# An AdaLN attention block with a top-1 LoRA FFN: the loop over head groups written out, and the modulation vectors summed over row blocks on VectorE

## The chip, the core and the metric

The kernel runs on one core of one Trainium2 chip. The metric is the device time of one execution in microseconds. Engines are called PE (TensorE), DVE (VectorE), ACT (ScalarE), POOL (GpSimd) and SP (SyncE, which here issues every DMA). PEld is TensorE's loading of weights.

## What is computed

One transformer block on 1024 tokens of 512 features, in fp32: two adaptive layer norms whose shift, scale and gate come from a small conditioning vector, causal attention with 32 query heads over 8 key and value heads, and a dense layer with a routed low-rank term.

```python
mod = (_silu(c) @ wmod).reshape(1, 6, 1, -1)          # c: 1x512, wmod: 512 x 3072
sa, ca, ga, sb, cb, gb = (mod[:, n] for n in range(6))
ga = (2 * (ga >= 0) - 1) * jnp.maximum(jnp.abs(ga), 0.25)   # gb likewise
h = _layernorm(x) * (1 + ca) + sa                     # x: 1 x 1024 x 512
x = x + ga * attn(h, wq, wk, wv, wo)                  # 32 heads of 128, 8 KV heads, rotary, causal softmax
h = _layernorm(x) * (1 + cb) + sb
x = x + gb * ffn(h, W, b, A, B, gate_w, gate_b)       # dense layer plus the LoRA rank that the router picks
```

## The kernel before

Work is laid out over 128 partitions, `T = 1024` tokens in eight tiles, `D = 512` features in `KC = 4` row blocks of 128. Products that need fp32 accuracy are taken as three fast ones: each operand is split into a high part (a copy by ACT) and a low part (the rest, by DVE), and high x high, high x low and low x high are added up in PSUM. Each of the five engines has a program of its own, written by hand in its order; semaphores count the steps, and `Numbers` works out ahead which count each wait needs.

Attention goes over eight groups, each with one key and value head and four query heads (`R = 4`). For a head `h`, `front(h)` takes the scores of row tiles 0 to 3 and ends with the second half of the weighted sum of the head before (`weighted(hb, 1)`, L582), and `back(h)` takes the scores of row tiles 4 to 7, the transposes of the softmax rows (`transposes`, L558, into two PSUM buffers), the first half of the weighted sum, and, as `fillers` says, projections in between: the query of the next head (`project`, L597), and for the last head the next group's key and value too. On ACT, `transposed_hi` (L861) copies each transposed block and DVE's `transposed_lo` (L1139) takes its rest, which sets a transpose buffer free. `masked` (L1127, DVE) adds the mask to scores and finds the row maximum, ACT takes the exponential (L853), DVE the reciprocal of the row sum (L1132), POOL the scaling (L1475).

Group 0 is written out, up to `front(3)`. Then a loop (`Fori`, seven turns) runs on every engine: `back(3)` of the group before, then `front` and `back` of heads 0 to 2 and `front(3)` of the next. Inside, the counts to wait for are `base + turn * per`, in registers. After it comes a tail with the last head and the FFN.

The modulation. `silu` (128 x 4) holds silu(c), one column per row block. `mod_w` is a view of `y` with four row blocks of `wmod`; SP fills it four times. At the start the columns of `sa` and `ca` come in by row blocks, between the tiles of `x`; TensorE multiplies `silu[:, 3, k:k+1]` with them over four row blocks, fp32, two passes of TensorE a product (L698). ACT copies the two rows to `vt` behind the fourth normalised tile (L987), TensorE turns them into columns (`modulation("first")`, L626), DVE puts them into `modc` (L1213), and ACT's scaling of the normalised, transposed tiles starts from that (L1000). In head 0 of group 0, `fillers` places `sb`, `cb`, `second` and the gates: `modulation` (L635) multiplies over four row blocks, for the gates with silu spread over 128 columns in `vt` (L1241), so that the gate appears on all partitions; DVE's `take_modulation` (L1210, L1218 to L1222) takes the results. `a_taken` sets the accumulator free, and the projection of query half (1, 1) stands behind the gates, in the bank of the first.

DVE's queue at these places: `front(0)` ends with `value_lo` (L1147); `back(0)` goes on with `masked(0, 4)`, sb, the remainders of tiles 0 and 1, `masked(0, 5)`, a reciprocal and cb. Later in it come `masked(0, 7)`, the remainders of tile 5, the low part of the next query half, a reciprocal, and the gates.

Of the kernel before, what the change touches and what calls it, by code (L numbers as in the profile page):

```python
# [22 lines left out]
P = 128  # L23
T = 1024
NT = T // P
D = 512
KC = D // P
HEADS, KV_HEADS, HD = 32, 8, 128
GROUPS = KV_HEADS
R = HEADS // KV_HEADS  # L30
# [236 lines left out]
def adaln_block(nc, x, wq, wk, wv, wo, ffn_w, ffn_b, ffn_a, ffn_bb, gate_w, gate_b, c, wmod, out):  # L267
# [6 lines left out]
    with ExitStack() as ctx:  # L274
# [19 lines left out]
        trig = sb("trig", [P, 2, T])  # L294
        mask = sb("mask", [P, T])
        ident = sb("ident", [P, P])
        stage = sb("stage", [P, 2, D])
        qc = sb("qc", [P, 2, HALF])
        qr = sb("qr", [P, 2, HALF])
# [49 lines left out]
        f_tmt, f_tmhi, f_tmlo, f_full = (sem(n) for n in ("f_tmt", "f_tmhi", "f_tmlo", "f_full"))  # L349
        f_gated, f_bias, f_y, f_out, stored = (sem(n) for n in ("f_gated", "f_bias", "f_y", "f_out", "stored"))  # L350
        b_in = sem("b_in")


        def row(i, n=None):
# [106 lines left out]
        def _(sp):  # L461
# [43 lines left out]
            sp.dma_start(y[:], x[0].rearrange("(t p) d -> p t d", p=P)).then_inc(y_in, 16)  # L505
            for what in W_GROUP[3:]:
                load(what, g0)
            with sp.Fori(0, GROUPS - 1) as turn:
                at = Group(1, turn)
                for what in W_NEXT:  # L510
                    load(what, at)
                for what in W_GROUP:
                    load(what, at)
# [19 lines left out]
        def _(pe):  # L533
# [83 lines left out]
            def modulation(m, at):  # L617


                name = ("mod", m)  # L620
                bank_free(name, at, 0)
                acc = ACC[:, N.slot("a", name, at), :]
                if m in ("first", "second"):
                    pe.wait_ge(a_taken, N.value("a", name, at) - 1)
                    for n in range(2 * KC):
                        mm = nc.tensor.matmul(acc[:, n:n + 1], vt[0:1, n * P:(n + 1) * P], ident[0:1, 0:1],  # L626
                                              start=True, stop=True)
                else:
                    chunk, arrived = {"sb": (0, 0), "cb": (1, 0), "ga": (0, 1), "gb": (1, 2)}[m]
                    pe.wait_ge(mod_in[arrived], 32)  # L630
                    gate = m in ("ga", "gb")
                    if gate:
                        pe.wait_ge(silu_done, 2)
                    for k in range(KC):
                        mm = nc.tensor.matmul(acc if gate else acc[0:1, :],  # L635
                                              vt[:, k * P:(k + 1) * P] if gate else silu[:, 3, k:k + 1],
                                              mod_w[:, k, chunk * D:(chunk + 1) * D], start=(k == 0), stop=(k == KC - 1))
                mm.then_inc(a_full, 1)

            def value_transposes(half, at):  # L640
# [50 lines left out]


            g0 = Group(0)
            pe.wait_ge(silu_done, 1)
            for k in range(KC):
                pe.wait_ge(mod_in[k], 16)
                for n, m in enumerate(("sa", "ca")):
                    mm = nc.tensor.matmul(ACC[0:1, N.slot("a", ("mod", m), g0), :], silu[:, 3, k:k + 1],  # L698
                                          mod_w[:, k, n * D:(n + 1) * D], start=(k == 0), stop=(k == KC - 1))
                    if k == KC - 1:  # L700
                        mm.then_inc(a_full, 1)

            pe.wait_ge(ident_in, 16)
            for half in range(2):
                for k in range(KC):
                    if k == 0:
                        pe.wait_ge(xn_done, 4 * (half + 1))
                    if half:
                        pe.wait_ge(h_done, k + 1)
                    for t in range(4):  # L710
                        mm = nc.tensor.transpose(S[:, k, t * P:(t + 1) * P],
                                                 x_tile(4 * half + t)[:, k * P:(k + 1) * P], ident[:])
                    mm.then_inc(xt_full, 1)
                    if half == 0 and k == 1:
                        modulation("first", g0)
            pe.wait_ge(h_done, KC)
            project(("k", 0), g0)
# [8 lines left out]
                front(h, g0)  # L726
                back(h, g0)
            front(R - 1, g0)
            with pe.Fori(0, GROUPS - 1) as turn:
                at = Group(1, turn)  # L730
                back(R - 1, Group(0, turn))
                for h in range(R - 1):
                    front(h, at)
                    back(h, at)
                front(R - 1, at)
# [113 lines left out]
        def _(act):  # L849
# [167 lines left out]
                front(h, g0)  # L1017
                back(h, g0)
            front(R - 1, g0)
            with act.Fori(0, GROUPS - 1) as turn:  # L1020
                at = Group(1, turn)
                back(R - 1, Group(0, turn))
                for h in range(R - 1):
                    front(h, at)
                    back(h, at)
                front(R - 1, at)
# [80 lines left out]
        def _(dve):  # L1107
# [117 lines left out]
            def fill(h, place, at, jobs=slice(None), back=0):  # L1225

                for what, which, ahead in fillers(h, place, at.g == back)[jobs]:
                    ahead -= back
                    if what in "qk":
                        times_cos((what, which), at, ahead)  # L1230
                    elif what == "v":
                        copy_values(which, at, ahead)
                    elif what == "wo":
                        add_output(which, at, ahead)
                    else:
                        take_modulation(which, at)
                        if which == "second":

                            dve.wait_ge(tab_in, 32)
                            for k in range(KC):  # L1240
                                ins = nc.vector.tensor_scalar(vt[:, k * P:(k + 1) * P], mask[:, 0:P],  # L1241
                                                              silu[:, 3, k:k + 1], None, ALU.add)
                            ins.then_inc(silu_done, 1)

            def front(h, at):
                hb, ahead = before(h, at)
                masked(h, 0, at)
                masked(h, 1, at)
                if h or not at.first:
                    fill(hb, 5, at, slice(-1, None), -ahead)  # L1250
                fill(h, 1, at)
                masked(h, 2, at)
                if h or not at.first:
                    transposed_lo(hb, 7, at, ahead)
                masked(h, 3, at)
                for i in range(3):
                    inverse(h, i, at)
                if h or not at.first:
                    rotated_lo(("q", (h, 1)), at)
                inverse(h, 3, at)  # L1260
                if h == 0 and not at.first:
                    rotated_lo(("k", 1), at)
                if h < R - 1:
                    split_lo(("q", h + 1), at)
                else:
                    split_lo(("wo", 3), at)
                if h or not at.first:
                    output_lo(hb, 1, at, ahead)
                if h == 0:
                    value_lo(0, at)  # L1270
                    value_lo(1, at)

            def back(h, at):
                last = h == R - 1
# [25 lines left out]
                output_lo(h, 0, at)  # L1300
                inverse(h, 6, at)
                masked(h, 7, at)
                transposed_lo(h, 5, at)
                rotated_lo(("q", ((h + 1) % R, 0)), at, int(last))
                inverse(h, 7, at)
# [21 lines left out]
            for t in range(NT):  # L1327
                dve.wait_ge(x_in[t], 16)
                norm(x_tile(t), t, ln_var)
            g0 = Group(0)  # L1330
            take_modulation("first", g0)
            for n in range(2 * KC):
# [20 lines left out]
                front(h, g0)  # L1353
                back(h, g0)
            front(R - 1, g0)
            with dve.Fori(0, GROUPS - 1) as turn:
                at = Group(1, turn)
                back(R - 1, Group(0, turn))
                for h in range(R - 1):
                    front(h, at)  # L1360
                    back(h, at)
                front(R - 1, at)
# [109 lines left out]
        def _(pool):  # L1472
# [47 lines left out]
                    rotate(("k", 0), at, 1)  # L1520


            for buf, tile in ((pa_hi, 11), (pa_lo, 11), (pb_hi, 27), (pb_lo, 27)):
                nc.gpsimd.memset(f32(buf[:, tile, :]), 0.0)
            g0 = Group(0)
# [22 lines left out]
                    pool.wait_ge(a_taken, N.value("a", ("mod", "ga"), g0))  # L1548
                back(h, g0)
            front(R - 1, g0)  # L1550
            with pool.Fori(0, GROUPS - 1) as turn:
                at = Group(1, turn)
                back(R - 1, Group(0, turn))
                for h in range(R - 1):
                    front(h, at)
                    back(h, at)
                front(R - 1, at)
# [52 lines left out]
```

## Time and profile before

| what | value |
|---|---|
| time, median of 3 runs | 1127.34 us |
| lowest and highest run | 1124.53 and 1131.8 us |
| span of the profiled execution | 1129.1 us |
| PE, DVE, ACT, POOL busy, share of the span | 97%, 66%, 57%, 46% |
| mean granted TensorE clock | 0.985 |
| moved by DMA | 37.66 MB, 33 GB/s on average |

The profile is of one execution. Its span runs from its first to its last instruction; of this execution's own time the profile gives that span alone, and it lies between the lowest and the highest of the three runs. Times in views are microseconds from the start of the span. Matmuls are pipelined, so PE's busy share holds overlaps and short gaps and isn't the share of its peak. An idle engine matters where the engine that sets the end waits for it.

### The profile page before, as it was taken

How to read it: one execution, taken by the hardware profiler on the slowest of the kernel's cores; microseconds unless marked ns; L12 is line 12 of the kernel's file. 1: busy time of each engine (PE TensorE's matmuls, PEld its weight loads, DVE VectorE, ACT ScalarE, POOL GpSimd, SP SyncE). 2: the span in 40 equal slices, each digit the busy share in tenths (PEclk: the TensorE clock that was granted, in tenths of full speed). 3: DMA queues.
4: the chain of work that ended last, by engine and by line, in shares of the span. 5: the costliest groups of instructions: out<-in, count | busy, mean ns of one | idle time of the engine just before them, and what ended most of it. 6: DMA issues, size and time to landing. Idle time of an engine off the chain costs nothing.

```text
span 1129.1 us, 19915 instructions
## 1 busy us (share of the span) xinstructions
PE 1090.7 (97%) x5800; PEld 918.5 (81%) x5800; DVE 746.7 (66%) x1746; ACT 640.6 (57%) x1402; POOL 514.5 (46%) x505
## 2 busy tenths in 40 slices
PE   6999999998999999999999989999999989999998
PEld 3678888887888888887888878887888878888875
DVE  4668865686547755687647855586656865478576
ACT  5547763576437654476527754476535764377543
POOL 2526552365325543365424742455524653255234
PEclk9999999999999999999999999999999999999999
DMA  6340100001000100001000110001000100002001
GB/s 212 138 135 27 45 19 10 20 22 37 19 0 19 39 28 9 10 28 37 21 0 19 28 39 10 2 27 39 19 9 19 28 29 19 0 19 66 10 20 56
DMA packets 38080, 37.66 MB, mean 33 GB/s; under 512 B 3108, under 2 KB 27812, under 8 KB 37864
## 3 DMA queue, kind: packets, MB, share of 16 engines
q1 hardware_dynamic: 37992, 36.82, 10.5%
q14 instruction: 74, 0.61, 0.2%
q8 instruction: 14, 0.23, 0.1%
HBM read 34.72 MB, written 2.10 MB: 33 GB/s over the span
## 4 chain that ended last, share of the span: by engine, by line
PE 87%; issue 5%; DVE 3%; ACT 2%; DMA 1%; POOL 1%; SPq 0%; ACTq 0%; POOLq 0%; DVEq 0%
PE accumulators L597 20%; PE accumulators L582 18%; PE scores L545 17%; PE accumulators L612 16%; PE transposed L558 10%; PE scores L818 2%; PE accumulators L635 1%; DVE wv_lo L1201 1%; DMA qr<-in_L_attn_x_dram 1%; PE transposed L647 1%; PE scores L827 1%; PE transposed L802 1%; ACT qr L882 1%; DMA trig<-in_L_ffn_W_dram 1%; DVE wq_lo L1201 0%
## 5 line engine op out<-in xcount | busy, mean ns | idle before, releaser
L1475 POOL TENSOR_SCALAR p_large<-p_large,rowinv 128x640 f32<-128x640 f32 (+3 forms) x128 | 125.9, 983 | 256.0 <-DVE rowinv L1132 255.8
L1139 DVE TENSOR_TENSOR pb_lo<-transposed,pb_hi 128x512 fp32r<-128x512 f32 (+3 forms) x256 | 138.9, 584 | 109.1 <-ACT pb_hi L861 108.1
L1484 POOL TENSOR_TENSOR qr<-qr,trig 128x512 f32<-128x512 f32 x80 | 104.1, 1301 | 216.2 <-ACT qr L882 216.2
L861 ACT ACTIVATE pb_hi<-transposed 128x512 fp32r<-128x512 f32 (+3 forms) x256 | 118.3, 515 | 127.6 <-PE transposed L558 125.7
L853 ACT ACTIVATE p_large<-p_large,negmax 128x640 f32<-128x640 f32 (+3 forms) x128 | 126.5, 988 | 45.8 <-DVE negmax L1127 45.3
L545 PE MATMUL scores<-k_hi,q_hi 128*128 128x512 f32 (+2 forms) x384 | 145.1, 378 | 0.0
L1127 DVE CUSTOM_DVE_ANT_0 p_large<-scores,mask 128x640 f32<-128x640 f32 (+3 forms) x128 | 128.6, 1018 | 15.0 <-PE scores L545 14.7
L1488 POOL TENSOR_TENSOR qc<-qc,qr 128x512 f32<-128x512 f32 x80 | 109.0, 1363 | 55.8 <-DVE qc L1164 48.6
L545 PE MATMUL scores<-k_hi,q_lo 128*128 128x512 f32 (+2 forms) x384 | 131.6, 343 | 0.0
L545 PE MATMUL scores<-k_lo,q_hi 128*128 128x512 f32 (+2 forms) x384 | 130.9, 341 | 0.0
L558 PE MATMUL transposed<-ident,p_large 128*128 128x128 f32 x832 | 112.7, 274 | 0.7
L1475 POOL TENSOR_SCALAR p_small<-p_small,rowinv 128x128 f32<-128x128 f32 (+3 forms) x128 | 98.1, 783 | 29.8 <-DVE rowinv L1132 29.7
L558 PEld LDWEIGHTS transposed<-ident,p_large 128*128 128x128 f32 x832 | 96.2, 140 | 14.2 <-DVE pb_lo L1139 4.1
L1189 DVE TENSOR_TENSOR y<-accumulators,y 128x512 f32<-128x512 f32 x64 | 44.3, 692 | 82.9 <-PE accumulators L612 82.9
L881 ACT ACTIVATE qr<-accumulators 64x512 f32<-64x512 f32 x80 | 47.7, 596 | 89.2 <-PE accumulators L597 87.8
L861 ACT ACTIVATE pa_hi<-transposed 128x128 fp32r<-128x128 f32 (+3 forms) x128 | 50.3, 432 | 71.6 <-PE transposed L558 54.4
L872 ACT ACTIVATE o_hi<-accumulators 128x512 fp32r<-128x512 f32 x64 | 38.4, 599 | 81.2 <-PE accumulators L582 81.2
L545 PEld LDWEIGHTS scores<-k_hi,q_lo 128*128 128x128 f32 x384 | 72.1, 188 | 6.9
L545 PEld LDWEIGHTS scores<-k_lo,q_hi 128*128 128x128 f32 x384 | 73.0, 190 | 4.9
L545 PEld LDWEIGHTS scores<-k_hi,q_hi 128*128 128x128 f32 x384 | 72.5, 189 | 4.8
L597 PE MATMUL accumulators<-h_hi,wq_hi 128*128 128x512 f32 x256 | 75.2, 418 | 0.7
L597 PE MATMUL accumulators<-h_lo,wq_hi 128*128 128x512 f32 x256 | 74.5, 416 | 0.0
(167 smaller groups left out, 2362.0 us busy)
## 6 DMA issues: line engine op xcount, KB each, us to landing
stage<-in_L_attn_wq_dram SPq DMA_DIRECT2D x32, 256.0 KB, 2.7
stage<-in_L_attn_wo_dram SPq DMA_DIRECT2D x32, 256.0 KB, 2.6
y<-in_L_wmod_dram SPq DMA_DIRECT2D x4, 512.0 KB, 5.7
stage<-in_L_attn_wk_dram SPq DMA_DIRECT2D x8, 256.0 KB, 2.7
stage<-in_L_attn_wv_dram SPq DMA_DIRECT2D x8, 256.0 KB, 2.8
y<-in_L_wmod_dram SPq DMA_DIRECT2D x1, 2048.0 KB, 10.1
y<-in_L_wmod_dram SPq DMA_DIRECT2D x2, 1024.0 KB, 5.1
y<-in_L_attn_x_dram SPq DMA_DIRECT2D x1, 2048.0 KB, 8.2
```

Of the source, the lines that this page charges most:

```text
L545: mm = nc.tensor.matmul(S_flat[:, c0 + key:c0 + key + n], a[:, i * P:(i + 1) * P], b[:, key:key + n], start=(k == 0), stop=(k == 2))
L558: mm = nc.tensor.transpose(TB[:, b, (j % 4) * P:(j % 4 + 1) * P], row(i)[:, j * P:(j + 1) * P], ident[:])
L582: mm = nc.tensor.matmul(acc[:, c0:HALF], v[:, j, :], pt, start=(hi and v is v_hi and j == 0), stop=(not hi and j == 4 * half + 3))
L597: mm = nc.tensor.matmul(acc, a[:, k, :], b[:, k, half * HALF:(half + 1) * HALF], start=(n == 0), stop=(n == 3 * KC - 1))
L612: mm = nc.tensor.matmul(acc, a[:, r, t * P:(t + 1) * P], b[:, r, :], start=(n == 0), stop=(n == 3 * R - 1))
L853: nc.scalar.activation(row(i), row(i), ACT.Exp, bias=negmax[:, i:i + 1], scale=-1.0, accum_out=rowsum[:, i:i + 1]).then_inc(s_exp, 1)
L861: nc.scalar.activation(pt_of(i, part, True), src, ACT.Copy).then_inc(t_hi, 1)
L1127: nc.vector.tensor_tensor_reduce(row(i), S_flat[:, c0:c0 + n], mask[:, T - n:T], -SCALE, 3.4e38, ALU.add, ALU.min, negmax[:, i:i + 1]).the ...
L1139: nc.vector.tensor_tensor(pt_of(i, part, False), src, f32(pt_of(i, part, True)), ALU.subtract).then_inc(t_lo, 1)
L1475: nc.gpsimd.tensor_scalar(row(i), row(i), rowinv[:, i:i + 1], 1.0, ALU.mult, ALU.mult).then_inc(s_norm, 1)
L1484: nc.gpsimd.tensor_tensor(qr[:, s, :], qr[:, s, :], trig[:, 1, half * HALF:(half + 1) * HALF], ALU.mult).then_inc(r_sin, 1)
L1488: nc.gpsimd.tensor_tensor(qc[:, s, :], qc[:, s, :], qr[:, s, :], ALU.add).then_inc(r_sum, 1)
```

## The change

Two things. First, on all five engines the loop over groups 1 to 7 becomes a Python loop that writes each group out with constants for counts and addresses. Second, the modulation vectors: DVE multiplies each row block of `wmod` by its column of silu and adds the four up in row block 0 of `mod_w`; TensorE then takes one product with a matrix of ones, which sums over the partitions. For sa and ca that goes tile by tile behind the first four norms, and the product stands behind the first four transposes, `modulation("first")` behind k = 3 rather than k = 1. For sb and cb the sums stand at the end of DVE's `front(0)`, for the gates behind `masked(0, 7)`. The spreading of silu into `vt` is left out.

```diff
+        ones = sb("ones", [P, P])
+        mod_summed, ones_set = sem("mod_summed"), sem("ones_set")
...
# SP, PE, ACT, DVE and POOL alike:
-            with pe.Fori(0, GROUPS - 1) as turn:
-                at = Group(1, turn)
-                back(R - 1, Group(0, turn))
+            for g in range(1, GROUPS):
+                at = Group(g)
+                back(R - 1, Group(g - 1))
...
# PE, modulation(m, at):
-                    chunk, arrived = {"sb": (0, 0), "cb": (1, 0), "ga": (0, 1), "gb": (1, 2)}[m]
-                    pe.wait_ge(mod_in[arrived], 32)
+                    chunk, summed = {"sb": (0, 2), "cb": (1, 3), "ga": (0, 4), "gb": (1, 5)}[m]
+                    pe.wait_ge(mod_summed, summed)
                     gate = m in ("ga", "gb")
-                    if gate:
-                        pe.wait_ge(silu_done, 2)
-                    for k in range(KC):
-                        mm = nc.tensor.matmul(acc if gate else acc[0:1, :],
-                                              vt[:, k * P:(k + 1) * P] if gate else silu[:, 3, k:k + 1],
-                                              mod_w[:, k, chunk * D:(chunk + 1) * D], start=(k == 0), stop=(k == KC - 1))
+                    mm = nc.tensor.matmul(acc if gate else acc[0:1, :], ones[:] if gate else ones[:, 0:1],
+                                          mod_w[:, 0, chunk * D:(chunk + 1) * D], start=True, stop=True)
...
# PE, start:
-            pe.wait_ge(silu_done, 1)
-            for k in range(KC):
-                pe.wait_ge(mod_in[k], 16)
-                for n, m in enumerate(("sa", "ca")):
-                    mm = nc.tensor.matmul(ACC[0:1, N.slot("a", ("mod", m), g0), :], silu[:, 3, k:k + 1],
-                                          mod_w[:, k, n * D:(n + 1) * D], start=(k == 0), stop=(k == KC - 1))
...
-                    if half == 0 and k == 1:
+                    if half == 0 and k == 0:
+                        pe.wait_ge(ones_set, 1)
+                        pe.wait_ge(mod_summed, 1)
+                        for n, m in enumerate(("sa", "ca")):
+                            nc.tensor.matmul(ACC[0:1, N.slot("a", ("mod", m), g0), :], ones[:, 0:1],
+                                             mod_w[:, 0, n * D:(n + 1) * D], start=True, stop=True).then_inc(a_full, 1)
+                    if half == 0 and k == KC - 1:
                         modulation("first", g0)
...
# DVE:
-                        if which == "second":
-                            dve.wait_ge(tab_in, 32)
-                            for k in range(KC):
-                                ins = nc.vector.tensor_scalar(vt[:, k * P:(k + 1) * P], mask[:, 0:P],
-                                                              silu[:, 3, k:k + 1], None, ALU.add)
-                            ins.then_inc(silu_done, 1)
+            def modulation_sum(arrived, count, c0, c1):
+                dve.wait_ge(mod_in[arrived], count)
+                total = mod_w[:, 0, c0:c1]
+                link(nc.vector.tensor_scalar(total, total, silu[:, 3, 0:1], None, ALU.mult))
+                for k in range(1, KC):
+                    ins = nc.vector.scalar_tensor_tensor(out=total, in0=mod_w[:, k, c0:c1], scalar=silu[:, 3, k:k + 1], in1=total,
+                                                         op0=ALU.mult, op1=ALU.add)
+                    if k < KC - 1:
+                        link(ins)
+                ins.then_inc(mod_summed, 1)
...
# end of front(h, at):
+                if h == 0 and at.first:
+                    modulation_sum(0, 32, 0, D)
+                    modulation_sum(0, 32, D, 2 * D)
...
# back(h, at), behind masked(h, 7, at):
+                if h == 0 and at.first:
+                    modulation_sum(1, 32, 0, D)
+                    modulation_sum(2, 32, D, 2 * D)
...
# start, behind norm(x_tile(t), t, ln_var):
+                if t < KC:
+                    dve.wait_ge(mod_in[t], 16)
+                    if t == 0:
+                        dve.wait_ge(silu_done, 1)
+                        link(nc.vector.tensor_scalar(mod_w[:, 0, :], mod_w[:, 0, :], silu[:, 3, 0:1], None, ALU.mult))
+                    else:
+                        ins = nc.vector.scalar_tensor_tensor(out=mod_w[:, 0, :], in0=mod_w[:, t, :], scalar=silu[:, 3, t:t + 1],
+                                                             in1=mod_w[:, 0, :], op0=ALU.mult, op1=ALU.add)
...
# POOL, first:
+            nc.gpsimd.memset(ones[:], 1.0).then_inc(ones_set, 1)
```

## Rows read from the trace of the kernel before

**Rows 1.** The page: its span, and part 1, busy time, share and instructions.
```profile
span 1129.1 us, 19915 instructions
...
PE 1090.7 (97%) x5800; PEld 918.5 (81%) x5800; DVE 746.7 (66%) x1746; ACT 640.6 (57%) x1402; POOL 514.5 (46%) x505
```
**Rows 2.** The list of waits: engine, line, releaser, us in total, times, longest.
```profile
ACT pa_hi L861 <- issue: 17.1, 6, 3.1
```
**Rows 3.** The chain of waits in order of time: start, us, what.
```profile
129.38 4.71 PE accumulators L582 x24
152.28 5.74 PE accumulators L597 x24
...
255.26 4.70 PE accumulators L582 x24
260.09 3.18 issue
...
281.90 5.74 PE accumulators L597 x24
...
930.34 5.74 PE accumulators L597 x24
```
**Rows 4.** Timeline of ACT at two edges: start, us, operation, count, idle before.
```profile
135.12 0.60 ACT L861 ACTIVATE pa_hi<-transposed 128x128 fp32r<-128x128 f32 x2 [0.39 <-PE transposed L558]
...
263.38 0.55 ACT L861 ACTIVATE pa_hi<-transposed 128x128 fp32r<-128x128 f32 x2 [2.80 <-issue]
```
**Rows 5.** Timeline of PE behind the first jump back.
```profile
264.10 1.00 PE L558 MATMUL transposed<-ident,p_small 128*128 128x128 f32 x7 [1.90 <-DVE pa_lo L1139]
265.23 1.86 PE L597 MATMUL accumulators<-h_hi,wq_hi 128*128 128x512 f32 x4
```
**Rows 6.** Windows: length, engines' busy time, granted clock, DMA share, GB/s.
```profile
264.00:269.00 5.00, 4.77 (x17) 3.72 (x18) 4.20 (x11) 3.14 (x7) 0.80 (x1) 0.66 0.19 56
```
**Rows 7.** The page, part 3: a queue's packets, MB, share of 16 engines.
```profile
q8 instruction: 14, 0.23, 0.1%
```
**Rows 8.** Groups of DVE's instructions by line and form: busy us, mean ns.
```profile
L1127 DVE CUSTOM_DVE_ANT_0 p_large<-scores,mask 128x1024 f32<-128x1024 f32 x32 | 39.2, 1224 | 13.1 <-PE scores L545 12.9 <-issue 0.2
...
L1241 DVE TENSOR_SCALAR vt<-mask,silu 128x128 f32<-128x128 f32 x4 | 1.5, 426 | 0.0
...
L1222 DVE SCALAR_TENSOR_TENSOR ga_b<-ga_b,accumulators 128x512 f32<-128x512 f32 x1 | 0.7, 686 | 0.0
```
**Rows 9.** Timeline of the start, all engines.
```profile
7.18 0.69 DVE L1318 BATCH_NORM_STATS2 stats<-qc 128x6 f32<-128x512 f32 x1 [3.42 <-DMA qc<-in_L_attn_x_dram]
...
8.12 0.15 DVE L1320 TENSOR_SCALAR rstd<-mv 128x1 f32<-128x1 f32 x1
...
13.04 0.69 DVE L1318 BATCH_NORM_STATS2 stats<-qr 128x6 f32<-128x512 f32 x1 [0.87 <-DMA qr<-in_L_attn_x_dram]
...
15.89 1.05 ACT L987 ACTIVATE vt<-accumulators 1x512 f32<-1x512 f32 x2
...
16.84 3.17 ACT L980 ACTIVATE p_large<-p_large,shift,rstd 128x512 f32<-128x512 f32 x4
```
**Rows 10.** Timelines of PE and DVE in head 0 of group 0, around sb and cb.
```profile
48.97 3.59 PE L635 MATMUL accumulators<-y,silu 128*1 128x512 f32 x8
...
51.05 1.27 DVE L1147 TENSOR_TENSOR v_lo<-transposed,v_hi 128x512 fp32r<-128x512 f32 x2
...
55.18 0.16 DVE L1132 RECIPROCAL rowinv<-rowsum 128x1 f32<-128x1 f32 x1
57.66 0.68 DVE L1210 COPY vt<-accumulators 1x512 f32<-1x512 f32 x1 [2.32 <-PE accumulators L635]
```
**Rows 11.** The same timelines around the gates.
```profile
70.94 1.23 DVE L1127 CUSTOM_DVE_ANT_0 p_large<-scores,mask 128x1024 f32<-128x1024 f32 x1 [0.42 <-PE scores L545]
...
73.62 0.15 DVE L1132 RECIPROCAL rowinv<-rowsum 128x1 f32<-128x1 f32 x1
...
77.12 1.39 PE L597 MATMUL accumulators<-h_hi,wq_hi 128*128 128x512 f32 x4
```

More of the change, by code:

```diff
@@ L507, in _ @@
                 load(what, g0)
-            with sp.Fori(0, GROUPS - 1) as turn:
-                at = Group(1, turn)
+            for g in range(1, GROUPS):
+                at = Group(g)
                 for what in W_NEXT:
@@ L693, in _ @@
             g0 = Group(0)
-            pe.wait_ge(silu_done, 1)
-            for k in range(KC):
-                pe.wait_ge(mod_in[k], 16)
-                for n, m in enumerate(("sa", "ca")):
-                    mm = nc.tensor.matmul(ACC[0:1, N.slot("a", ("mod", m), g0), :], silu[:, 3, k:k + 1],
-                                          mod_w[:, k, n * D:(n + 1) * D], start=(k == 0), stop=(k == KC - 1))
-                    if k == KC - 1:
-                        mm.then_inc(a_full, 1)
             pe.wait_ge(ident_in, 16)
@@ L728, in _ @@
             front(R - 1, g0)
-            with pe.Fori(0, GROUPS - 1) as turn:
-                at = Group(1, turn)
-                back(R - 1, Group(0, turn))
+            for g in range(1, GROUPS):
+                at = Group(g)
+                back(R - 1, Group(g - 1))
                 for h in range(R - 1):
@@ L1019, in _ @@
             front(R - 1, g0)
-            with act.Fori(0, GROUPS - 1) as turn:
-                at = Group(1, turn)
-                back(R - 1, Group(0, turn))
+            for g in range(1, GROUPS):
+                at = Group(g)
+                back(R - 1, Group(g - 1))
                 for h in range(R - 1):
@@ L1329, in _ @@
                 norm(x_tile(t), t, ln_var)
+                if t < KC:
[6 more added lines that the diff above has]
+                                                             in1=mod_w[:, 0, :], op0=ALU.mult, op1=ALU.add)
+                        if t < KC - 1:
+                            link(ins)
+                        else:
+                            ins.then_inc(mod_summed, 1)
             g0 = Group(0)
@@ L1355, in _ @@
             front(R - 1, g0)
-            with dve.Fori(0, GROUPS - 1) as turn:
-                at = Group(1, turn)
-                back(R - 1, Group(0, turn))
+            for g in range(1, GROUPS):
+                at = Group(g)
+                back(R - 1, Group(g - 1))
                 for h in range(R - 1):
@@ L1550, in _ @@
             front(R - 1, g0)
-            with pool.Fori(0, GROUPS - 1) as turn:
-                at = Group(1, turn)
-                back(R - 1, Group(0, turn))
+            for g in range(1, GROUPS):
+                at = Group(g)
+                back(R - 1, Group(g - 1))
                 for h in range(R - 1):
```

## The prediction, made before the change was run

> **What bounds the kernel now.** I began with the page. TensorE is busy for 97% of the span [rows 1], so a microsecond saved on another engine counts only where TensorE waits for that engine. The list of waits came next. The one that matters stands there as ScalarE waiting on "issue", that is for nothing the profile shows: six waits, 17.1 us together, all ahead of the copy at L861 [rows 2]. The loop over groups runs seven times and so jumps back six times; the first operation of its body on ScalarE is that copy (`back(R - 1)`, `transposed_hi`). At the fall-through into the loop the same copy waits 0.39 us, for its transpose; at the first jump back it waits 2.80 us [rows 4]. So the six waits are the price of the loop's jump on ScalarE. TensorE feels it through its transpose buffers: the transposes stand 1.90 us for VectorE's remainder of that copy, and the projection behind them starts at 0.465 us a matmul (1.86 for four) [rows 5], where the value projection needs 0.239 (5.74 for 24) [rows 3]. The granted clock over those 5 us is 0.66 [rows 6], a mixture of the two levels, 1.2 and 2.4 GHz.
>
> **The loop written out.** I price an edge on the chain of waits, between two points that TensorE passes in every group: the start of the second-half weighted sum of head 3 and the start of the value projection of the next group. Without a jump (fall-through) that takes 152.28 - 129.38 = 22.90 us; over the first jump it takes 281.90 - 255.26 = 26.64. The rest of a group, value projection to weighted sum, is 255.26 - 152.28 = 102.98. From 255.26 to 930.34 there lie six edges and five such rests: 675.08 - 5 x 102.98 = 160.2, and less 6 x 22.90 = 137.4 that leaves **22.8 us** [rows 3], 3.8 an edge: about 1.9 of standing, 1.6 of the low clock, the rest small waits. If every edge were as cheap as the first jump's 3.74, it would be 22.4; I take the bounds 21.5 to 24.1. This time is TensorE's own, so it goes one for one into the end. What hides the price of longer code is fetching ahead: all of ScalarE's waits on issue are those six [rows 2], and group 0 and the loop's first turn, 260 us of code run for the first time, show none. One queue for instructions moved 14 packets with 0.23 MB [rows 7], 16 KB each; written-out code needs more of them, spread over the span.
>
> On this the Trainium skill ("Runtime: NRT & Kernel Launch", section "Instruction fetch mechanics") says that code is fetched ahead in sequence and mostly unseen, and that a taken branch out of the fetched pages stalls the engine for a fetch. By that rule the whole 22.8 us go; the trace agrees with 2.80 us at the jump and none on the way.
>
> The dynamic values of semaphores inside the loop become constants. I price that at nothing: TensorE is the cover, and the fall-through turn, which has them too, is my base.
>
> **The modulation vectors.** Four fp32 products per vector become one; the sum over the four row blocks goes to VectorE. That happens in three places.
>
> *The start (shift and scale of the first norm).* Each of the first four tiles now has, behind its norm, an operation on 128x1024. The nearest row is 1.22 us (mask addition, 1024 wide) [rows 8]. The norm takes 7.18 to 8.27, 1.09 us [rows 9]. So VectorE: 8.27 + 1.26 = 9.5; three further rounds of 1.05 + 1.26 give 16.4 for the sum, 15.2 for the fourth norm, which ended at 13.04 + 1.09 = 14.1 before. ScalarE's fourth normalised tile moves from 15.9 to 17.0. Before, its copies of the two rows followed directly (15.89 to 16.94) [rows 9]; the eight products were ready. Now TensorE only begins at 17.0: four transposes (0.22 each at the low level, from 1.00 for seven at the high [rows 5]), then two products of two passes. A pass takes 3.59/8 = 0.45 at the high level [rows 10]; TensorE has done nothing before, so I take 0.9 until the clock rises inside the second product: 17.0 + 0.9 + 1.75 + 1.2 = 20.9. Copy until 21.55, and the four remaining tiles (3.17) until 24.7, against 20.0: **+4.7 us**. Behind that ScalarE paces as before. Bounds: 2.6 (high clock, the first operation 0.69) and 5.2 (low throughout). The memset on GpSimd comes in its idle start.
>
> *Shift and scale of the second norm, head 0.* VectorE gets two sums of 512 columns in front of `masked(0, 4)`. The operation with a scalar and two tensors took 0.686, a linked step 0.04 more [rows 8]; four are 2.9 us, two sums 5.8. For the first of the four the row nearest in form, 128 columns from SBUF, took 0.43; so 0.43 to 0.69, and I take 0.69, the same width. GpSimd stands idle there, waiting for the row sums queued behind. VectorE finished `value_lo` at 52.32, TensorE had reached the product at 48.97 already [rows 10], so nothing hides the sums. Queued behind them are `masked(4)`, the copy of sb, two remainders, `masked(5)`, a reciprocal: 52.32 to 55.34 before, 3.0; then the copy of cb, 0.7 [rows 10]. 52.32 + 5.8 + 3.0 + 0.7 = 61.8, when TensorE can turn the rows, instead of 58.34: **+3.5 us**. The 2.6 us that each product loses on TensorE are inside that wait. Bounds 3.0 (0.43) and 5.2 (low clock through the query projection behind).
>
> *The gates.* The sums stand behind `masked(0, 7)`, which ended at 72.17. 72.17 + 5.8 = 78.0; the remainders, the query's and the reciprocal (72.17 to 73.77 before) until 79.6; the four gate operations, 4 x 0.73, until 82.5 [rows 8, 11]. The projection of q(1,1) waits for the first gate's bank: 82.7 instead of 77.12, +5.6. TensorE has by then done two short products in 12 us, so I add 1.5 for the low clock as at the loop's edges: **+7.1 us**. Bounds 5.1 and 8.6. The four additions that spread silu (4 x 0.426) [rows 8] go, but VectorE waited then. SP's reload of `y` and weight loads wait for the products too, and are needed a head later.
>
> In all 4.7 + 3.5 + 7.1 = **+15.3 us**, bounds 10.7 and 19.0. The Trainium skill ("VectorE: DVE Perf Modes", section "The perf-mode tier table") gives fp32 `tensor_scalar` in SBUF twice the rate, and operations on two tensors none of it; by that, an estimate, the first operation of each sum would be nearer the short row, and the +15.3 would be about 13.8. No row here shows that operation at this width.
>
> **Sum.** -22.8 + 15.3 = -7.5 us. The profiled execution spans 1129.1, inside the spread of the runs (1124.5 to 1131.8) and 1.8 above their median; what lies around the span can't be told from that spread. Against its span the sum gives 1121.6, against the median 1127.3 it gives **1119.8**, -0.7%.
>
> **Rivals.**
>
> 1. *The sums for the gates hide.* VectorE waited for TensorE's products there before; were the sums done in time, TensorE would keep 5.1 us (sixteen passes become four) rather than lose 7.1: 1119.8 - 12.2 = 1107.6. Against it: VectorE takes its work in order, and the sums stand behind `masked(0, 7)`, which TensorE's last scores release. I give it 0.10.
> 2. *The other side: written-out code isn't fetched in time.* Each engine now runs through new code in all groups; if a fetch comes late once per group, the 3.8 us an edge stay, and the modulation's loss alone is left: 1127.3 + 15.3 = 1142.6, +1.4%. For it: the loop lets an engine reuse what it holds, and the few packets [rows 7] fit that. Against it: the first 260 us. It turns the sign from 7.5 us of stalls, 1.25 per edge. I give it 0.15, with 0.03 for a part of it only.
> 3. *My forecast:* both parts act as worked out, 0.75; its own range is 1127.3 - 24.1 + 10.7 = 1113.9 to 1127.3 - 21.5 + 19.0 = 1124.8.
>
> **How the numbers follow.** A measurement of this kernel can tell about 1% from no change, so faster means below 1116.1 and slower above 1138.6. The forecast lies mostly within 1%; I give 0.14 of its 0.75 to the stretch below 1116.1. With rival 1 that is 0.24 faster; 0.61 plus the partial rival's 0.03 within 1%, 0.64; slower 0.12. The range starts at rival 1's 1108 and ends at 1131, where half of the six edges keep their 22.8; the full rival 2 stays outside.
>
> **What would show it.** Right: no wait of ScalarE on issue at L861; from weighted sum to value projection 22.9 us in each group; TensorE waiting for VectorE's sums, some 6 us before sb and 4 before ga; modc written near 24 instead of 19; q(1,1) near 82.7 + 8.2 = 90.9. Wrong would be: waits on issue anywhere on the way; sums ready before TensorE comes; or operations of 512 columns far from 0.7 us, slowed by GpSimd or fast.

## The result: 0.46% faster, and the profile after

| | before | after |
|---|---|---|
| time, median of 14 runs each | 1127.41 us | 1122.52 us |
| lowest and highest run | 1124.15 and 1131.8 us | 1121.0 and 1125.47 us |
| span of the profiled execution | 1129.1 us | 1120.4 us |

The ratio is 0.9954 [0.9941, 0.9967], or -4.9 us against the -7.5 forecast; 1119.8 was forecast and 1122.52 came, inside the range of 1108 to 1131. The interval lies clear of 1, so there is a gain, though it is less than the 1% that the prediction called the least to be told. After's profiled execution took 1122.28 us, 1.9 more than its span; in the runs below the difference is 1.75 to 2.03. Before's profiled execution therefore took about 1131, near the slowest of its runs; so the spans differ by 8.7 where the medians differ by 4.9.

The page of the kernel after: its span, part 1, and two instruction queues of part 3 (packets, MB, share). They answer to [rows 1] and [rows 7].

```profile
span 1120.4 us, 17071 instructions
...
PE 1071.3 (96%) x5764; PEld 909.3 (81%) x5764; DVE 759.7 (68%) x1762; ACT 641.4 (57%) x1402; POOL 516.5 (46%) x506
...
q8 instruction: 48, 0.79, 0.3%
...
q14 instruction: 37, 0.30, 0.1%
```

TensorE is still the engine that sets the end. DVE gained 13 us of work: the sums, less the spreading of silu. The code moved in more packets on one queue, 48 for 14, and in fewer on the other, 37 for 74.

The chain of waits of after, in order of time (start, us, what), against [rows 3]: the second-half weighted sum of head 3 and the value projection behind it, at the fall-through of before and at its first jump.

```profile
144.14 4.67 PE accumulators L586 x24
166.98 5.69 PE accumulators L601 x24
...
269.90 4.71 PE accumulators L586 x24
292.79 5.70 PE accumulators L601 x24
```

Both edges now take 22.84 and 22.89 us, as the fall-through did before (22.90); over the jump it was 26.64. The rest of a group, value projection to weighted sum, takes 269.90 - 166.98 = 102.92, and 102.98 in before: the longer code has no price there. The wait of ScalarE on issue [rows 2, 4] is gone; its copy behind the second of these edges shows the 0.40 us of a wait for its transpose (timeline of ACT, after):

```profile
275.65 0.60 ACT L858 ACTIVATE pa_hi<-transposed 128x128 fp32r<-128x128 f32 x2 [0.40 <-PE transposed L562]
```

So the loop's gain arrived, and the modulation took more back than forecast. The start of after, timeline of all engines, against [rows 9]:

```profile
7.76 0.75 DVE L1342 TENSOR_SCALAR y<-y,silu 128x1024 f32<-128x1024 f32 x1
...
14.44 1.27 DVE L1344 SCALAR_TENSOR_TENSOR y<-y,silu 128x1024 f32<-128x1024 f32 x1
...
18.50 3.57 PE L709 MATMUL accumulators<-y,ones 128*1 128x512 f32 x4
...
22.11 0.59 ACT L984 ACTIVATE vt<-accumulators 1x512 f32<-1x512 f32 x1 [1.12 <-PE accumulators L709]
24.24 1.94 PE L630 MATMUL accumulators<-ident,vt 1*128 1x1 f32 x16
26.22 0.16 DVE L1210 COPY modc<-accumulators 128x4 f32<-128x4 f32 x1 [6.47 <-PE accumulators L630]
26.48 1.42 ACT L997 ACTIVATE scores<-scores,modc 128x512 f32<-128x512 f32 x2 [0.97 <-DVE modc L1211]
```

The sum is done at 15.7, but the passes of the two products take 3.57/4 = 0.89 us on average, the other transposes and the turning of the rows come behind, and `modc` is written at 26.22. ScalarE, forecast to set this stretch with its own work, waits 0.97 us for it.

Timelines of after around the second norm's vectors and the gates (DVE and PE), against [rows 10, 11]:

```profile
57.77 0.47 DVE L1239 TENSOR_SCALAR y<-y,silu 128x512 f32<-128x512 f32 x1
58.27 2.33 DVE L1241 SCALAR_TENSOR_TENSOR y<-y,silu 128x512 f32<-128x512 f32 x3
...
60.74 1.86 PE L636 MATMUL accumulators<-y,ones 128*1 128x512 f32 x2 [6.18 <-DVE y L1241]
...
82.06 2.04 PE L636 MATMUL accumulators<-y,ones 128*128 128x512 f32 x2 [4.36 <-DVE y L1241]
...
84.82 2.05 PE L636 MATMUL accumulators<-y,ones 128*128 128x512 f32 x2 [0.71 <-DVE y L1241]
...
88.36 0.69 DVE L1219 SCALAR_TENSOR_TENSOR ga_b<-ga_b,accumulators 128x512 f32<-128x512 f32 x1
89.10 2.08 PE L601 MATMUL accumulators<-h_hi,wq_hi 128*128 128x512 f32 x4 [2.24 <-DVE ga_b L1219]
...
94.39 1.39 PE L562 MATMUL transposed<-ident,p_large 128*128 128x128 f32 x7
```

TensorE stands 6.18 us for the first sum and 4.36 for the first gate's, as forecast. VectorE works on the first gate until 89.05, and the projection of q(1,1) then runs at the low clock, 89.10 to 94.39, 5.3 us where it took 3.0 (77.12 to 80.16) before. The granted clock of that stretch is 0.50 of 2.4 GHz, the level of 1.2 (windows of after; the clock is the third number from the end):

```profile
82.00:94.00 12.00, 8.99 (x16) 4.84 (x17) 9.52 (x16) 0.00 (x0) 1.12 (x1) 0.50 0.48 166
```

### The profile page after: what moved, and what is told of

It is laid out like the page before. It is cut to its first block, busy times and chain, and to the rows that moved or that the text cites. A ratio compares the mean times of both kernels' runs of the same rounds, so it can differ in the third digit from the quotient of the medians.

```text
span 1120.4 us, 17071 instructions
## 1 busy us (share of the span) xinstructions
PE 1071.3 (96%) x5764; PEld 909.3 (81%) x5764; DVE 759.7 (68%) x1762; ACT 641.4 (57%) x1402; POOL 516.5 (46%) x506
## 4 chain that ended last, share of the span: by engine, by line
PE 90%; DVE 4%; ACT 2%; DMA 1%; issue 1%; POOL 1%; SPq 0%; POOLq 0%; ACTq 0%; DVEq 0%
PE accumulators L601 21%; PE accumulators L586 19%; PE scores L549 18%; PE accumulators L616 16%; PE transposed L562 11%; PE scores L815 2%; DVE wv_lo L1198 1%; DVE y L1241 1%; PE scores L824 1%; PE transposed L799 1%; PE transposed L647 1%; DMA trig<-in_L_ffn_W_dram 1%; DVE qc L1161 0%; DMA qc<-in_L_attn_x_dram 0%; ACT qr L879 0%
## 5 line engine op out<-in xcount | busy, mean ns | idle before, releaser
L1124 DVE CUSTOM_DVE_ANT_0 p_large<-scores,mask 128x640 f32<-128x640 f32 (+3 forms) x128 | 128.6, 1018 | 12.5 <-PE scores L549 12.1
L601 PE MATMUL accumulators<-h_hi,wq_hi 128*128 128x512 f32 x256 | 72.0, 403 | 2.2 <-DVE ga_b L1219 2.2
L1161 DVE TENSOR_TENSOR qc<-accumulators,trig 128x512 f32<-128x512 f32 x80 | 55.0, 687 | 27.4 <-ACT qr L879 26.8
```

The costliest lines, as they stand in the source:

```text
L601: mm = nc.tensor.matmul(acc, a[:, k, :], b[:, k, half * HALF:(half + 1) * HALF], start=(n == 0), stop=(n == 3 * KC - 1))
L1124: nc.vector.tensor_tensor_reduce(row(i), S_flat[:, c0:c0 + n], mask[:, T - n:T], -SCALE, 3.4e38, ALU.add, ALU.min, negmax[:, i:i + 1]).the ...
```

## The experiments

All times are medians with ratios to runs of the kernel before on the same chip. The medians of before in these comparisons are 1128.44 to 1129.69 us, and 1127.41 beside after; so a difference between two kernels out of different comparisons is good to about 2 us, and the traces say more.

| kernel | us | ratio, 95% interval |
|---|---|---|
| e1_loop_only | 1104.55 | 0.9784 [0.9759, 0.9808] |
| e2_modulation_only | 1145.12 | 1.0146 [1.0117, 1.0175] |
| e3_act_only | 1125.06 | 0.9962 [0.9945, 0.9979] |
| e4_all_but_act | 1125.73 | 0.9968 [0.995, 0.9985] |
| e5_act_dve | 1105.24 | 0.9788 [0.9762, 0.9815] |
| e6_tensor_busy | 1127.55 | 0.9981 [0.9968, 0.9993] |
| e7_gate_sums_early | 1116.21 | 0.9878 [0.9855, 0.9901] |
| e8_gates_hidden | 1105.04 | 0.9779 [0.9759, 0.9798] |
| e9_tensor_busy_less | 1117.24 | 0.99 [0.9881, 0.9919] |

### Each half alone

e1_loop_only is the kernel before with the loop written out on all five engines; e2_modulation_only is after with the loops kept.

```diff
# e1: on before; e2: the reverse on after
-            with pe.Fori(0, GROUPS - 1) as turn:
-                at = Group(1, turn)
-                back(R - 1, Group(0, turn))
+            for g in range(1, GROUPS):
+                at = Group(g)
+                back(R - 1, Group(g - 1))
```

> The kernel before with the loop written out on all five engines and nothing else. My theory: the six jumps go and nothing comes in their place, 22.8 us by the trace; the medians of the changed kernel moved by 4.9 only, and with 14.8 lost by the modulation in its trace that leaves 19.7. So 1104.5 to 1107.7 us, no wait of ScalarE on issue at its copy of the first transposed tile, and 22.9 us from weighted sum to value projection in every group. Rival: longer code has a price of its own, spread over the groups: then less than 15 us are gained and the stretches from value projection to weighted sum are longer than 102.98.

> The changed kernel with the loop kept on all five engines, so that only the sums of the modulation on VectorE are new. My theory: slower by what the changed kernel's trace shows up to the end of group 0, 14.8 us (5.5 at the start, 1.4 around the second norm's vectors, 7.8 at the gates): 1142 us, and the six waits of ScalarE on issue are there, 2.4 to 3.1 us each. Rival: the modulation costs less and the loop's writing out brought less than the trace says: then 1132 to 1137.

Measured: 1104.55 us with the loop alone, -23.9 against 1128.44 for before beside it, with an interval of 21.7 to 27.2 that holds the forecast 22.8; and 1145.12 with the modulation alone, +16.7, interval 13.2 to 19.7. After is 18.0 us above e1. The list of waits of e2 keeps what the jumps cost:

```profile
ACT pa_hi L858 <- issue: 17.1, 6, 3.0
```

Added up, the halves give -7.2 where both together gave -4.9. The intervals, some 3 us to either side, allow that they simply add up and don't show it more closely. The first half alone is faster than the kernel before and than the kernel after.

### Whose jump it is

The forecast laid the edge to ScalarE's jump. e3_act_only writes the loop out on ACT alone, e4_all_but_act on the four others.

```diff
# e3: ACT only; e4: the same edit on SP, PE, DVE and POOL
-            with act.Fori(0, GROUPS - 1) as turn:
+            for g in range(1, GROUPS):
```

> The kernel before with the loop written out on ScalarE alone; the other four engines keep their loops. My theory: TensorE waits at the edge for ScalarE only, so the gain is that of all five, within 2 us: 1105 to 1109. Rival: each engine's jump costs as much and ScalarE's was only the last; then VectorE's or GpSimd's own jump takes its place, the transposes at the edge still stand over 1 us, and the gain is under 12 us: over 1115.

> The reverse: the loop written out on all engines but ScalarE. My theory: ScalarE's six waits on issue stay at 2.4 to 3.1 us, TensorE stands 1.9 us at each edge as before, and the time is that of before within 3 us: 1125 to 1130. Rival: the wait is made by the other engines' jumps too: then at least 8 us are gained, under 1119.

e4 came as expected, 1125.73. e3 didn't: 1125.06 instead of 1105 to 1109, where its rival had over 1115. Its list of waits has the six waits again, on another engine:

```profile
DVE pa_lo L1139 <- issue: 15.1, 6, 2.8
```

Timeline of e3 at the first edge, ACT, DVE and PE:

```profile
258.90 0.60 ACT L861 ACTIVATE pa_hi<-transposed 128x128 fp32r<-128x128 f32 x2 [0.39 <-PE transposed L558]
261.99 0.62 DVE L1139 TENSOR_TENSOR pa_lo<-transposed,pa_hi 128x128 fp32r<-128x128 f32 x2 [2.76 <-issue]
...
262.34 0.99 PE L558 MATMUL transposed<-ident,p_small 128*128 128x128 f32 x7 [2.21 <-DVE pa_lo L1139]
```

ScalarE's copy is on time, and VectorE, which jumps at the same place and takes the remainder of that copy, stalls 2.76 us by itself. In before that wait stood behind ScalarE's late copy and was put down to it. The revised theory is that the jumps of ACT and DVE run side by side and each alone is enough for the whole price, while those of PE, POOL and SP are hidden. e5_act_dve writes the loop out on these two and keeps it on the other three:

> The kernel before with the loop written out on ScalarE and VectorE; TensorE, GpSimd and SyncE keep their loops. With ScalarE alone written out, VectorE waited on issue at its own first operation of the body, six times and 15.1 us in all, where ScalarE's wait had been. Theory now: these two jumps run side by side and each alone is enough for the whole stall; the jumps of the others lie under slack. Then the gain is that of all five engines, 1104.5 us within 3. Rival: GpSimd's or TensorE's jump is next in line: some wait stays at the edge, and the time is over 1110.

Measured 1105.24, the same as e1 within its interval. The chain of waits of e5 at the first edge:

```profile
253.07 4.68 PE accumulators L582 x24
...
275.90 5.75 PE accumulators L597 x24
```

That is 22.83 us where e3 takes 26.74, e4 26.97 and before 26.64. Over all six edges, the time above 22.90 an edge is 22.8 us in before, 21.2 in e4, 17.1 in e3 and nothing in e5. So the edge costs the later of two stalls, either one alone costs most of the price, and both had to go.

### What the slow rate behind idle stretches costs

e6_tensor_busy adds to after products on TensorE that nobody reads, so that it isn't idle ahead of the products in dispute: at the start, and around the gates. e9_tensor_busy_less has fewer of them at the start. They are additional; no part of the computation is left out.

```diff
# on after, PE; e6: range(100), e9: range(52)
+            for n in range(100):
+                nc.tensor.matmul(S[:, 3, 0:P], ident[:], ident[:], start=True, stop=True)
...
# modulation(m, at): 18 ahead of ga, 6 ahead of gb, 12 behind gb
+                for _ in range(n):
+                    nc.tensor.matmul(S[:, 0, :], h_hi[:, 0, 0:P], h_hi[:, 0, 0:HALF], start=True, stop=True)
```

> The changed kernel with products on TensorE that nobody reads: 100 of 128x128 ahead of the first transposes, and 18, 6 and 12 of 512 columns around the two gate products. They leave VectorE's sums where they are and only keep TensorE at work while it would wait. Theory: of the 17.5 us that the modulation costs up to head 1, some 2 at the start and 2.3 at the gates are the low level of the clock; they go, and the first two products take 1.8 us instead of 3.6, the projection behind the gates 3.0 instead of 5.5: 1117 to 1119 us. Rival: the loss is the wait for VectorE alone, or the added work gets in the way: 1121 to 1125.

e6 was slower than after, 1127.55, and missed both of its ranges, because its products at the start, 0.25 us each, ran until 29.0 and held up the first transposes, which stood at 17.48 in after. Timeline of PE, e6:

```profile
3.82 25.21 PE L706 MATMUL scores<-ident 128*128 128x128 f32 x200 [3.82 <-DMA ident<-identity]
28.86 0.38 PE L714 MATMUL scores<-ident,qc 128*128 128x128 f32 x2
...
29.39 1.88 PE L721 MATMUL accumulators<-y,ones 128*1 128x512 f32 x4
```

The products of sa and ca took 1.88 us there, though, and from head 0's first scores to those behind q(1,1) it was 42.2 us against 44.8 in after. e9 therefore has a shorter row of idle products at the start:

> The kernel after with the idle products of e6_tensor_busy around the gates, and at the start 52 of them instead of 100, which at 0.25 us each from 3.82 end near 17, where the first real transposes begin. Theory, that the low clock is the rest of the modulation's loss: transposes from 17.5, the two products of sa and ca in 1.9 us instead of 3.57, modc some 2 us earlier than 26.22, scores of head 0 near 48.7 instead of 50.69; with the 2.6 us that e6_tensor_busy gained at the gates the span is 1120.4 - 2.0 - 2.6 = 1115.8 and the time 1117.7 (1116.5 to 1119.5). Rival, that modc is set by the copies and the turning whatever the clock: the start stays at 50.7 and the time is 1119.7 to 1121.

Measured 1117.24, 5.3 us under after. Timeline of PE, e9:

```profile
3.82 13.54 PE L706 MATMUL scores<-ident 128*128 128x128 f32 x104 [3.82 <-DMA ident<-identity]
...
18.54 1.88 PE L721 MATMUL accumulators<-y,ones 128*1 128x512 f32 x4
...
21.80 1.94 PE L634 MATMUL accumulators<-ident,vt 1*128 1x1 f32 x16
...
48.23 0.28 PE L549 MATMUL scores<-k_hi,q_hi 128*128 128x256 f32 x1
...
79.39 1.12 PE L644 MATMUL accumulators<-y,ones 128*128 128x512 f32 x2 [0.19 <-DVE y L1253]
...
86.53 1.21 PE L601 MATMUL accumulators<-h_hi,wq_hi 128*128 128x512 f32 x4 [0.49 <-DVE ga_b L1231]
...
90.11 0.36 PE L549 MATMUL scores<-k_hi,q_hi 128*128 128x256 f32 x1
```

Head 0's scores begin at 48.23 against 50.69 in after, 2.5 us less; the scores behind q(1,1) at 90.11 against 95.53, 5.4 less. So the slow rate behind idle stretches holds 2.5 us at the start and 2.9 at the gates. The rest of the gap to e1, whose same two points lie at 43.90 and 78.03, is 4.3 at the start and 12.1 in all; by subtraction it goes to VectorE's sums and what they move. 12.1 + 5.4 = 17.5 by the traces, 18.0 by the medians.

### The sums for the gates in another place

e7_gate_sums_early takes after and moves only the two sums of the gates, ahead of the remainders of tile 4.

```diff
# back(h, at)
+                if h == 0 and at.first:
+                    modulation_sum(1, 32, 0, D)
+                    modulation_sum(2, 32, D, 2 * D)
                 transposed_lo(h, 4, at)
                 masked(h, 6, at)
...
-                if h == 0 and at.first:
-                    modulation_sum(1, 32, 0, D)
-                    modulation_sum(2, 32, D, 2 * D)
                 transposed_lo(h, 5, at)
```

> The changed kernel with the two sums for the gates moved up in VectorE's queue, ahead of the remainder of tile 4, where VectorE stood 4.6 us for ScalarE. Theory: the price at the gates is the place in the queue: the sums take 5.4 us, 4.6 of it idle time, TensorE's projection q(1,1) starts about 5 us earlier and the clock stays higher: 1114 to 1117 us. Rival: the data of the gates' vectors lands too late for that place (it is fetched behind the products of sb and cb), or the remainder of tile 4 is then late and holds the transposes: under 2 us gained, 1120 to 1124.

Measured 1116.21, 6.3 under after. Timeline of PE, e7:

```profile
77.22 0.84 PE L562 MATMUL transposed<-ident,p_large 128*128 128x128 f32 x6 [1.22 <-DVE pb_lo L1136]
...
79.29 1.88 PE L636 MATMUL accumulators<-y,ones 128*128 128x512 f32 x4
...
85.34 2.05 PE L601 MATMUL accumulators<-h_hi,wq_hi 128*128 128x512 f32 x4 [4.17 <-DVE ga_b L1219]
```

The gates' products now start without a wait, at 79.29 instead of 82.06, and what remains in front of the projection is VectorE's four gate operations (4.17 us of standing). It costs 1.2 us ahead of the transposes. From head 0's first scores to those behind q(1,1) it is 39.4 us against 44.8 in after: 5.4 of the gates' 7.7 us came from where the sums stand in VectorE's queue, the slow rate that follows included.

e8_gates_hidden asks whether the sums can win at all: e1, with the gates alone by sums, in the place where silu was spread, and the projection of q(1,1) ahead of the gates' products. The vectors of both norms stay on TensorE as before.

```diff
# on e1
-        (0, 5): wo(4, 5, 6) + mod("ga", "gb") + [("q", (1, 1), 0)],
+        (0, 5): [("q", (1, 1), 0)] + mod("ga", "gb") if first else wo(4, 5, 6) + [("q", (1, 1), 0)],
...
# DVE, take_modulation, behind "second": in place of the spreading of silu
+                            modulation_sum(1, 32, 0, D)
+                            modulation_sum(2, 32, D, 2 * D)
```

> The loop written out on all engines, the start and the vectors of the second norm as in the kernel before, and only the gates by sums on VectorE: these sums stand where silu was spread (VectorE idle for 4.8 us behind it), and the query projection q(1,1) goes ahead of the gate products, so that it doesn't wait for the gate's bank. Theory: this is the place where the idea pays: TensorE keeps up to 5 us of the sixteen passes that become four, 1099 to 1102 us against 1104.5 of the loop alone. Rival: the sums or the gates' four operations come into the way of the remainders behind them: 1103 to 1107, nothing gained.

Measured 1105.04 against e1's 1104.55 (ratios to before 0.9779 and 0.9784, with intervals that overlap almost wholly): no gain that can be told. By the traces, e8 takes 0.3 us less than e1 from head 0's first scores (44.77, e1 43.90) to the scores behind the last of the waits that follow here (86.27, e1 85.74). Timeline of PE, e8:

```profile
68.07 0.85 PE L560 MATMUL transposed<-ident,p_large 128*128 128x128 f32 x6 [1.34 <-DVE pb_lo L1143]
...
75.03 1.12 PE L637 MATMUL accumulators<-y,ones 128*128 128x512 f32 x2 [1.16 <-DVE qc L1168]
...
78.51 1.06 PE L560 MATMUL transposed<-ident,p_large 128*128 128x128 f32 x8 [0.35 <-DVE pb_lo L1143]
...
83.30 1.20 PE L584 MATMUL accumulators<-pb_lo,v_hi 128*128 128x512 f32 x4 [1.20 <-DVE pb_lo L1143]
```

TensorE has twelve passes fewer, the 5.1 us of rival 1, and stands for VectorE in these four waits, 4.05 us in all, none of which e1 has. The sums, 7.1 us there (1.08 + 2.33 + 0.48 + 3.24), went to an engine that TensorE depends on at every transpose.

## Why the prediction held in its sum and missed in a term

**The loop: size right, cause incomplete.** -22.8 was forecast; the edges of after show 22.84 and 22.89 instead of 26.64, and the loop alone gives -23.9 (21.7 to 27.2). The step that failed is "the six waits are the price of the loop's jump on ScalarE": e3 took that jump away and gained 3.4 us of the 23.9 (2.4 to 6.2); e5 took VectorE's as well and gained all. The list of waits charges a wait to the releaser that came last, and a stall that runs beside it doesn't show. On the size nothing hung on it, since all engines were changed; a reader who had written out ACT alone would have been wrong by 20 us.

The Trainium skill ("Runtime: NRT & Kernel Launch", section "Instruction fetch mechanics") says that a taken branch to code outside the pages that the engine holds stalls it for a fetch. The traces agree for ACT (2.80 us) and DVE (2.76 in e3); no wait of TensorE on issue is seen at its jump in e5.

**The start: the term that was mis-sized.** +4.7 was forecast, bounds 2.6 to 5.2; against e1 it measured 6.8 (43.90 to 50.69), against the profiled execution of before 5.5 (45.14). Six traces have the old start, and head 0's scores begin at 43.90 (e1, the earliest) to 45.14 (before, the latest); against their mean, 44.5, it is 6.2. Even 5.5 lies above the upper bound. Two steps failed. "I take 0.9 until the clock rises inside the second product" gave 2.95 us for the two products; they took 3.57, and the transposes behind them were slow too. (The 0.22 for a transpose at the low level doesn't follow from its row, 1.00 for seven, which makes it 0.29; the four took 1.02 us, 17.48 to 18.50, where 0.9 was forecast.) And ScalarE's scaling of four tiles was taken as the last thing to end (24.7); TensorE still had three row blocks of transposes and the turning of the rows to do, so `modc` came at 26.22 and was what ScalarE waited for. The forecast had `modc` "near 24". With idle products ahead of it, e9 shows it some 2.4 us earlier; the other 4.3 us stay there and go, by subtraction, to the order itself.

**The second norm's vectors: right.** +3.5 was forecast. The turning of the rows moved from 57.25 in e1 to 67.03, 9.8 us, of which 6.8 are the start: 3.0, the lower bound, for the reason given there: the first operation of a sum took 0.47, not the 0.69 that was taken. The low clock in the query projection behind, the upper bound, fell upon before's profiled execution (4.44 us for its twelve products, from 60.34) and not upon after's (2.88, from 68.87).

**The gates: right, a little short.** +7.1 was forecast and 17.5 - 6.8 - 3.0 = 7.7 came: 5.0 until the projection starts and 2.7 in its low clock, where 5.6 and 1.5 were forecast. The slow rate cost nearly twice the forecast, and the shorter wait made up for part of that by chance. q(1,1) began at 89.10, forecast 90.9.

**The duration of a sum.** Groups of DVE's instructions by form, of after (busy us, mean ns), against [rows 8]:

```profile
L1241 DVE SCALAR_TENSOR_TENSOR y<-y,silu 128x512 f32<-128x512 f32 x12 | 9.0, 752 | 0.4
...
L1239 DVE TENSOR_SCALAR y<-y,silu 128x512 f32<-128x512 f32 x4 | 1.9, 478 | 0.0
...
L1342 DVE TENSOR_SCALAR y<-y,silu 128x1024 f32<-128x1024 f32 x1 | 0.8, 754 | 0.0
```

At 1024 columns the operation with one tensor takes 0.75 and that with two 1.27: 0.59 of the time. The Trainium skill ("VectorE: DVE Perf Modes", section "The perf-mode tier table") gives fp32 `tensor_scalar` in SBUF twice the rate of `tensor_tensor`; the trace agrees in direction, with 0.59 rather than 0.5 and `scalar_tensor_tensor` as the operation on two tensors. The sum of +13.8 by that rule was further off than the +15.3, since what was missed lay elsewhere.

**The rivals.** That the sums for the gates hide: fell, TensorE waited 4.36 and 0.71 us for them; e8 shows that a place where they partly hide gives nothing that can be told. That written-out code isn't fetched in time: fell, no wait on issue of ACT or DVE above 0.2 us in after, whose q8 moved 48 packets for 14.

In all: -22.8 forecast and -23.9 measured for the loop, +15.3 forecast and +16.7 (from before) or +18.0 (from e1) for the modulation. The loop gave more than forecast and the modulation took more, so part of the agreement in the total is chance; and the stated range of 1108 to 1131 is wide for a change of 5 us.

## What to carry to other kernels

Where several engines run one loop, each has its jump, and the list of waits shows only the one that ends last; price the edge from a turn that has no jump, and write out every engine that stalls, not the one that is named. Work moved from the engine that sets the end to one that feeds it pays only if the order leaves it a hole; count what is queued behind it first. And when TensorE stands idle ahead of a short product, take the slow rate to its end as the upper bound: the first products (3.57 us, 0.89 a pass) and the q(1,1) of after (5.3 us) stayed slow, while in e7 the last third of q(1,1) was fast again (2.05, 1.83 and 1.09 us for four products each).

## What the runs showed of the hardware

**Code packets.** The queue q8 moved 14 packets wherever PE kept its loop (before, e2, e3, e5) and 48 where PE, POOL and SP were written out (e1, e4, e7, e8, after). e6 and e9 add work on TensorE alone to after, and moved 50 and 49 with q14 unchanged at 37: q8 carries TensorE's code. q14 moved 74 packets in before, 51 in e3, which differs on ACT alone, and 32 in e5, which differs from e3 on DVE alone: q14 carries the code of both, and with their loops gone it moved fewer. For POOL and SP no run here separates the two.

**A slow start that the granted clock doesn't tell.** In the stretch of after in which the products of sa and ca took 0.89 us a pass, the granted clock reads 1.00; in that of e9, where they took 0.47, it reads the same (the first line after's, the second e9's windows).

```profile
17.40:24.00 6.60, 6.52 (x19) 3.06 (x20) 2.17 (x8) 2.48 (x4) 2.70 (x7) 1.00 0.20 83
```

```profile
17.40:22.00 4.60, 4.05 (x22) 2.16 (x22) 2.70 (x9) 2.63 (x5) 3.23 (x8) 1.00 0.34 137
```

What is shown is that TensorE had done nothing before 17.48 in the one and 13.5 us of products in the other; at the gates, the granted clock does fall to 0.50.

**VectorE beside GpSimd.** The sums were slower where GpSimd worked. Timelines of POOL and DVE, e8:

```profile
60.11 0.91 POOL L1487 TENSOR_SCALAR p_large<-p_large,rowinv 128x768 f32<-128x768 f32 x1 [4.15 <-DVE rowinv L1136]
60.22 1.08 DVE L1232 TENSOR_SCALAR y<-y,silu 128x512 f32<-128x512 f32 x1
...
63.57 0.48 DVE L1232 TENSOR_SCALAR y<-y,silu 128x512 f32<-128x512 f32 x1
64.09 3.24 DVE L1234 SCALAR_TENSOR_TENSOR y<-y,silu 128x512 f32<-128x512 f32 x3
64.31 1.68 POOL L1496 TENSOR_TENSOR qr<-qr,trig 128x512 f32<-128x512 f32 x1 [3.29 <-ACT qr L886]
```

Beside GpSimd's scaling the first operation took 1.08 us and alone 0.48; three linked ones took 3.24 beside its rotary product, 2.33 alone; e7 shows the same pair, 0.95 and 3.24. That GpSimd is the cause is read from these overlaps, and no run took it away.
